# Output projection of a paged-attention block: who makes the first rests, and where the state-space functions stand

**Profile.** One profiled execution on the slowest core, in us unless ns is written; L12 is line 12 of the kernel. 1 busy time (PEld: TensorE's weight loads), 2 busy tenths in 40 slices (PEclk: granted clock), 3 DMA queues, 4 the chain that ended last, 5 costly groups with the idle time before them and its releaser, 6 DMA issues. The chain is left out here.

```text
span 1436.6 us, 30566 instructions
## 1 busy us (share of the span) xinstructions
PE 1371.1 (95%) x8311; PEld 1119.4 (78%) x8311; DVE 954.4 (66%) x2588; ACT 819.7 (57%) x2122; POOL 746.3 (52%) x970
## 2 busy tenths in 40 slices
PE   7999999989999999999999999998989998999998
PEld 5778888868788888888888888887878874656696
DVE  4688878857666766667666767666970028888537
ACT  4689989975555656565556666564322234455312
POOL 1277767774555556555555656554756642122022
PEclk9999999989999999999999999999999999999999
DMA  7543433446778788878787878873111150000341
GB/s 227 152 138 112 135 115 110 133 138 203 221 239 243 239 245 241 242 229 249 233 242 234 246 240 246 239 237 87 52 38 51 51 205 3 0 0 0 128 159 58
DMA packets 246426, 228.39 MB, mean 159 GB/s; under 512 B 29201, under 2 KB 209585, under 8 KB 244593
## 3 DMA queue, kind: packets, MB, share of 16 engines
q1 hardware_dynamic: 216080, 134.70, 32.0%
q0 software_dynamic: 30304, 93.20, 21.3%
HBM read 200.44 MB, written 27.34 MB: 159 GB/s over the span
## 5 line engine op out<-in xcount | busy, mean ns | idle before, releaser
L249 POOL DMA_INDIRECT gathered_values<-in_v,idx_now x256 | 260.5, 1017 | 115.2 <-issue 59.9
L860 DVE CUSTOM_DVE_ANT_0 wk<-psum,wk 128x544 f32<-128x544 f32 x256 | 185.5, 725 | 186.0 <-PE psum L772 178.6
L891 ACT ACTIVATE wk<-psum 128x512 f32<-128x512 f32 x256 | 152.9, 597 | 239.8 <-PE psum L778 239.8
L792 PE MATMUL psum<-wk,gathered_values 128*128 128x128 f32 x2048 | 271.2, 275 | 2.7 <-DMA gathered_values<-v_dram 1.4
L792 PEld LDWEIGHTS psum<-wk,gathered_values 128*128 128x128 f32 x2048 | 248.8, 192 | 4.4 <-DMA gathered_values<-v_dram 2.4
L414 POOL TENSOR_SCALAR roped<-raw,wk 128x128 f32<-128x128 f32 x320 | 185.4, 596 | 103.1 <-DVE raw L596 102.7
L885 ACT ACTIVATE wk<-wk,small 128x544 f32<-128x544 f32 x256 | 191.7, 749 | 29.2 <-DVE small L864 5.0
L771 PE MATMUL psum<-gathered_keys,qb 128*128 128x288 f32 x512 | 171.8, 417 | 15.4 <-DMA gathered_keys<-in_kT 7.9
L628 PE MATMUL psum<-w_high,x_high 128*128 128x512 f32 x384 | 157.4, 410 | 9.4 <-DVE w_low L537 9.4
L778 PE MATMUL psum<-ident,wk 128*128 128x128 f32 x1024 | 154.2, 273 | 1.0 <-DVE wk L840 1.0
L772 PE MATMUL psum<-gathered_keys,qb 128*128 128x256 f32 x512 | 153.1, 381 | 0.0
(11 more groups left out here) (255 smaller groups left out, 2564.1 us busy)
## 6 DMA issues: line engine op xcount, KB each, us to landing
gathered_keys<-in_kT SPq DMA_DIRECT2D x1024, 64.0 KB
q_dram<-stage_q SPq DMA_DIRECT2D x64, 256.0 KB, 2.3
qb<-q_dram POOLq DMA_DIRECT2D x64, 256.0 KB
gathered_values<-in_w SPq DMA_DIRECT2D x11, 1024.0 KB, 5.7
wo_raw<-in_wo SPq DMA_DIRECT2D x32, 256.0 KB, 2.6
big<-lag_dram SPq DMA_DIRECT2D x32, 256.0 KB, 5.2
v_dram<-stage_v SPq DMA_DIRECT2D x64, 64.0 KB, 2.1
k_dram<-stage_q SPq DMA_DIRECT2D x16, 256.0 KB, 2.4
```

Source lines behind the costliest of these rows:

```text
L249: pool.indirect_dma_start(out=value_block(m, half, k), out_offset=None, in_=t["v"].rearrange("a g k n -> (a g k) n"), in_offset=bass.Indir ...
L792: ins = nc.tensor.matmul(out_bank(j // HALF)[:, r * P:(r + 1) * P], value_block(m, slot, k)[:, r * D:(r + 1) * D], probs_t[:, j % 2, k * P ...
L860: nc.vector.tensor_tensor_reduce(out=masked[:, j % 2, :], in0=scores_bank(j), in1=mask[:, j // HK, :], scale=1.0, scalar=-3.0e38, op0=ALU. ...
L891: nc.scalar.activation(probs_t[:, j % 2, :], turned_bank(), ACT.Copy).then_inc(p_copied, 1)
```

**Starting point.**

| what | value |
| --- | --- |
| median of 3 runs | 1441.63 us (1436.58 to 1441.97) |
| profiled execution: its time, its span | 1438.34 us, 1436.6 us |
| busy over the span: PE, DVE, ACT, POOL | 95%, 66%, 57%, 52% |
| the output projection's products, first start to last start | 994.8 to 1177.4 us |
| 994 to 1006 us: busy PE, DVE, ACT, POOL | 11.24, 9.74, 4.23, 8.57 of 12 us; granted clock 0.72 |
| 1050 to 1100 us: busy PE, DVE, ACT, POOL | 45.93, 19.51, 13.05, 30.27 of 50 us; granted clock 0.97 |

**Reference program.**

```python
# L0_cond: attention over a paged cache, 32 query heads of width 128, 1024 tokens
o = jnp.einsum('bhqk,bkhd->bqhd', probs, v_all).reshape(bsz, seqlen, HQ * D)
cond = jnp.einsum('bse,de->bsd', o, Wo)          # 1024 x 4096 times 4096 x 512
# L0_cond2: a state-space convolution, used much later
dt = jnp.exp(log_dt)
A = -jnp.exp(log_A_real) + 1j * A_imag
dtA = A * dt[:, None]
P = dtA[:, :, None] * jnp.arange(length)
Cs = Cc * (jnp.exp(dtA) - 1.0) / A
K = 2.0 * jnp.einsum('hn,hnl->hl', Cs, jnp.exp(P)).real
```

**Change tried.** Three things are changed in the output projection, and none elsewhere.

- VectorE makes the rests of heads 0, 1 and 2, and GpSimd starts at head 3.
- TensorE takes head 0's 24 products in the order of the part they need: all 8 of high with high, then the 8 with the output's rest (a semaphore of its own tells of it), then the 8 with the weights' rest. All other heads keep the old order.
- In ScalarE's program the first two exponentials stand behind the split of head 3 instead of head 1, and every later function stands one head further back.

```diff
-            for h in range(2, PEELED):                 # GpSimd
+            for h in range(RING, PEELED):
                 split(h, h % 2, h % RING)
...
+            def multiply_in_order():                   # TensorE
+
+                for weights, o, ready, count in ((wo_high, out_high, high_ready, 2), (wo_high, out_low, out_low_ready, 1), (wo_low, out_high, low_ready, 1)):
+                    pe.wait_ge(ready, count)
+                    for j in range(KT):
+                        for half in range(HT):
+                            ins = nc.tensor.matmul(bank(m, j * HT + half), exact(weights[:, 0, j * P:(j + 1) * P]),
+                                                   exact(o[:, 0, half * 512:(half + 1) * 512]),
+                                                   start=weights is wo_high and o is out_high, stop=False)
+                ins.then_inc(head_done, 1)
+
+            multiply_in_order()
+            for h in range(1, PEELED):
+                multiply(h, h % RING, False, False)
...
-            for h in range(2):                         # VectorE
+            for h in range(RING):
                 dve.wait_ge(high_ready, 2 * h + 1)
-                nc.vector.tensor_tensor(exact(out_low[:, h, :]), out_t[:, h, :], out_high[:, h, :], ALU.subtract)
+                nc.vector.tensor_tensor(exact(out_low[:, h, :]), out_t[:, h, :], out_high[:, h, :], ALU.subtract).then_inc(out_low_ready, 1)
                 dve.wait_ge(high_ready, 2 * h + 2)
-                nc.vector.tensor_tensor(exact(wo_low[:, h, :]), m.wo_raw[:, h, :], wo_high[:, h, :], ALU.subtract).then_inc(low_ready, 1)
+                nc.vector.tensor_tensor(exact(wo_low[:, h, :]), m.wo_raw[:, h % 2, :], wo_high[:, h, :], ALU.subtract).then_inc(low_ready, 1)
...
             functions = {                              # ScalarE: behind which head
-                4: half_re, mag_b, mag_a    6: sh, ch    8: ang_b    9: ang_a    12: ang_a2
+                5: half_re, mag_b, mag_a    7: sh, ch    9: ang_b   10: ang_a    13: ang_a2
             }
             for h in range(PEELED):
                 split(h, h % 2, h % RING, h // 2 + 1)
-                if h == 1:
+                if h == 3:
                     act.wait_ge(ssm_in, 16 * 7)
                     nc.scalar.activation(dt, log_dt, ACT.Exp).then_inc(gen_s, 1)
                     nc.scalar.activation(a_re, log_a, ACT.Exp).then_inc(gen_s, 1)
```

More of the change, by code:

```diff
@@ L947, in project_out @@
     high_ready, low_ready = sem("high_ready"), sem("low_ready")
+    out_low_ready = sem("out_low_ready")
     head_done = sem("head_done")
@@ L999, in split @@
                 pool.wait_ge(high_ready, 2 * h + 2)
-                if isinstance(h, int) and h == 2:
-                    pool.wait_ge(low_ready, 2)
+                if isinstance(h, int) and h == RING:
+                    pool.wait_ge(low_ready, RING)
                 nc.gpsimd.tensor_tensor(exact(wo_low[:, n, :]), m.wo_raw[:, i, :], wo_high[:, n, :], ALU.subtract).then_inc(low_ready, 1)
-            for h in range(2, PEELED):
+            for h in range(RING, PEELED):
                 split(h, h % 2, h % RING)
@@ L1027, in multiply @@
                     ins.then_inc(head_done, 1)
-            for h in range(PEELED):
-                multiply(h, h % RING, h == 0, False)
+            def multiply_in_order():
[10 more added lines that the diff above has]
+                multiply(h, h % RING, False, False)
             with pe.Fori(0, LOOPS - 1) as it:
@@ L1157, in _ @@
             functions = {
[L1158 to L1162, removed]
+                5: (("half_re", th, half_re, ACT.Tanh), ("mag_b", m.fac_b, mag_b, ACT.Exp), ("mag_a", m.fac_a, mag_a, ACT.Exp)),
+                7: (("sh", sh, arg_s, ACT.Sin), ("ch", ch, arg_c, ACT.Sin)),
+                9: (("ang_b", mag_b, ang_b, ACT.Sin),),
+                10: (("ang_a", mag_a, ang_a, ACT.Sin),),
+                13: (("ang_a2", cnt_a, ang_a, ACT.Sin),),
             }
```

**Effect.** The kernel needs nearly the same time, 0.2% less.

The kernel after took 1436.70 us (median of 16 runs, 1431.30 to 1441.18) against 1439.17 us (16 runs, 1436.26 to 1444.32) for the kernel before on the same chip. The ratio is 0.998, with a 95% interval of 0.997 to 0.9989: a small gain of about 0.2%, inside the range that was forecast and within 0.5% of the kernel before, the outcome to which the prediction gave most of its chance. Ratios and intervals are taken over all runs and need not equal the quotient of two medians. Note that the executions of one kernel spread by 8 to 10 us, so a single total says little about 2 us. Stages inside a trace say more.

What follows compares the result with a forecast made beforehand. TensorE was taken to bound the kernel, with two stops in the output projection. From 1441.6 us, +0.2 (5.6 later chain start less 5.44 for the head) and -1 for the chain gave about 1440.8 us, range 1435.5 to 1445.

Steps and rivals of the forecast that it cites:

- the later start of the chain: VectorE's chain before the last sine: exponentials behind head 3 end about 1004.0 instead of 998.3, so it starts 5.6 us later.
- -5.44 us for the head: ScalarE's last function in the output projection: moved back one head, it leaves TensorE 18 heads instead of 19, worth 5.44 us.
- a shorter chain: VectorE's chain beside 11 GpSimd heads: a slightly longer free stretch at its end, allowed 1 us.
- its starting value: The time of the kernel before from which the forecast sum starts: 1441.6 us.
- the end of head 0's products: TensorE at the projection's start: head 0 finishes at about 1001.9 instead of 1003.3, saving 1.4 us.
- The 1.4 us won at the start: TensorE's first stop: high products begin at 993.36 instead of 994.76, but the gain goes into a longer second stop.
- The stop was forecast at about 5.6 us: TensorE's second stop, before head 13 in the kernel before: grows from 4.07 us to about 5.6 us.
- VectorE's third head: VectorE's rests at the projection's start: the third head costs nothing, as it fits in before the chain.

**Why the prediction was right, and where a step was off.**

The main cause of the outcome: the end of the stage (the output projection, from head 0's first rounded part to the last product) is set by the last sine, which ScalarE computes between its splits and whose argument ends VectorE's chain (68.18 us before, 67.35 us after, from the end of the second exponential to the start of this sine); the next splits stand behind it, and TensorE stops a second time until the rests of the next head are there (4.07 us before, 4.58 us after). In the change the sine came 3.44 us later (78.18 us after the projection's start, was 74.74 us) and had 5.33 us less behind it, nearly the one head of 5.44 us by which it was moved back. The sum of these two is -1.89 us of a stage of 186 us. The measured medians differ by 2.5 us, ratio 0.998 (0.997 to 0.9989). The prediction had -0.8 us and a range of 1435.5 to 1445 us; it gave the right reason, with a term that was off. Its three terms were +5.6 us for the later start of the chain, -5.44 us for the head and -1 us for a shorter chain; the traces have +4.27, -5.33 and -0.83 us, so the first was off by 1.33 us and the two others by less than 0.2 us each. The forecast of 1440.8 us as such was 4.1 us above the measured time, and 2.4 us of that is its starting value: the median of three runs was 1441.63 us, that of sixteen 1439.17 us.

- **The moved function is worth one head, 5.44 us.** Right for what is left behind the sine (5.33 us less). With only the functions' places moved, the kernel took 1435.74 us against 1438.21 us, and the stage fell by 4.0 us and not by more, as ScalarE then splits one more head before the last sine: GpSimd had 12 heads to do beside the chain in place of 11, and the chain took 71.15 us in place of 68.18. Of the two parts tried alone on the kernel before it is the only one that gains.
- **With the two exponentials behind head 3, whose split waits for head 0's products, the chain starts 5.6 us later, which takes the head's gain back.** Right in kind, too large. The chain started 4.27 us later (10.83 us after the projection's start, was 6.56 us). The term that was mis-sized is the end of head 0's products: the prediction had it 1.4 us earlier, and in the traces it is 2.51 us earlier (9.02 us after the projection's start, was 11.53 us). The first product starts 1.36 us earlier, as forecast; the rest is the clock, which was granted at half for less long. It was back at 1.00 within 4.7 us of the first product, and in the kernel before only after about 6 us.
- **The 1.4 us won at the start by the new order of head 0's products go into a longer second stop.** As a statement of what the order is worth, this step failed for this change. It is true where the exponentials stay behind head 1: with the order alone changed, the second stop grew from 4.07 to 6.78 us and the time did not move (ratio 1.0004). But the change ties the exponentials to head 0's end, so the sine follows the start. With the old order put back in the changed kernel the stage grew by 1.5 us and the second stop stayed at 4.74 us. The stop was forecast at about 5.6 us, which is 4.07 + 0.2 + 1.4 without the 1 us that the sum allows for a shorter chain; it came out at 4.58 us.
- **VectorE's third head costs nothing.** Right, and it gains nothing. With GpSimd making head 2's rests again in the changed kernel the chain took 67.31 us, against 67.35.
- **The chain still runs beside 11 GpSimd heads and may be 1 us shorter.** Right: 0.83 us. What the prediction did not say is why the count stays at 11. The function's new place brings a head in at the end, and the later exponentials leave head 2 out at the start, whichever engine makes its rests. The count of heads mattered more than the phase: two kernels with 12 heads beside the chain had chains of 71.0 and 71.2 us, five with 11 heads had 67.3 to 68.2 us. With GpSimd's subtractions for nine of these heads narrowed to 8 columns, the chain fell to 39.6 us besides a wait of 5.64 us for ScalarE, the second stop vanished and the kernel took 1427.87 us, against 1439.02 us for the kernel before on the same chip.

How one engine's subtractions stretch the other's chain is plain in the timeline of the changed kernel. A subtraction, multiplication or addition on 32 columns takes 0.19 us alone, as in the first row, and beside GpSimd it ends when GpSimd's operation ends:

```profile
1045.58 0.19 DVE L1104 TENSOR_TENSOR wk<-wk 128x32 f32<-128x32 f32 x1
...
1046.42 2.39 POOL L999 TENSOR_TENSOR out_low<-big,out_high 128x1024 fp32r<-128x1024 f32 x1 [3.16 <-ACT out_high L1166]
1046.46 2.40 DVE L1108 TENSOR_TENSOR wk<-wk 128x32 f32<-128x32 f32 x1
1048.77 1.30 POOL L1003 TENSOR_TENSOR wo_low<-wo_raw,wo_high 128x512 fp32r<-128x512 f32 x1
1048.89 1.23 DVE L1109 TENSOR_TENSOR wk<-wk 128x32 f32<-128x32 f32 x1
```

GpSimd's subtraction ends at 1048.81 and VectorE's small operation at 1048.86; the next pair ends at 1050.07 and 1050.12. The Trainium skill, "SBUF — State Buffer", section "Who interferes with whom", states that a VectorE instruction with two SBUF inputs contends with a GpSimd instruction that reads SBUF, and that the one which comes second blocks fully and is not merely slowed. These rows agree: 2.40 us for an operation that takes 0.19 us alone, with its end at GpSimd's end.

Why the gain is so small: the three parts do not add. The places alone give -4.0 us of stage. With the new order of head 0's products added, the sine comes at the same distance (77.65 us and 77.63 us): TensorE only comes earlier to the same wait, stops for 5.24 us and not 1.68 us, and is granted half clock behind it, and the stage is 2.75 us longer. These are one trace each, and the ratios to the kernel before, 0.9995 (0.9983 to 1.0007) and 0.9977 (0.9964 to 0.999), overlap. With the exponentials then put behind head 3 and head 2's rests given to VectorE, the chain starts 4.18 us later but is 3.65 us shorter, with 11 heads beside it and not 12, so the sine comes only 0.53 us later. The stage is 0.7 us shorter all the same, 184.08 us, through less time at half clock behind the stop, and that differs from run to run. The exponentials' move by itself was not tried.

**What to carry to other kernels.**

Find out who sets the release of the last stop before you shorten the way to it: work that starts earlier but meets the same wait wins nothing, and may lose a little when a lower clock is granted behind the longer stop. Where one engine's long chain of small dependent steps runs beside another engine's wide operations, count those operations and not the chain's work; here each GpSimd head of 3.7 us cost the chain about 3 us (67.35 us with 11 heads, 39.6 us with nine of them narrowed). Judge parts of a change together as well as alone, because moving the functions back by a head, all but the exponentials, took more off the stage by itself (4.0 us) than the whole change (1.9 us), though the ratios of the full times, 0.9977 and 0.998, can't tell these two apart.

**What the runs showed of the hardware that was not expected.**

- **The same stop had different clock costs.** All of the kernels with the new order stop for 2.55 us before head 0 and then make 8 products at once. These took 2.99 us in the kernel after, 3.44 us with the order alone changed and 3.53 us with head 2's rests back on GpSimd, all at least partly at half clock (1.2 GHz). They took 2.12 us with GpSimd's subtractions narrowed and 2.11 us with the order and the functions' places changed but the exponentials left behind head 1, both at full clock (2.4 GHz): over the first 1.7 us the granted clock was 0.50 in the third of these five and 1.00 in the last. Here are the rows of these two:

```profile
992.29 3.53 PE L1036 MATMUL psum<-out_high,wo_high 128*128 128x512 f32 x8 [2.55 <-ACT wo_high L1168]
```

```profile
992.46 2.11 PE L1036 MATMUL psum<-out_high,wo_high 128*128 128x512 f32 x8 [2.55 <-ACT wo_high L1168]
```

- **Behind the second stop as well.** From the first product behind it to the stage's end, time beyond 5.44 us a head was 0.28 us after a stop of 1.68 us, 1.77 us after 4.07 us, 1.89 us after 4.58 us and 1.84 us after 4.74 us, but 3.07 us after 4.54 us in another kernel, 3.07 us after 5.24 us and 2.96 us after 6.78 us. So differences of 1 us between stages with such stops should not be read as the work of an edit.
- **The stretching goes both ways.** With GpSimd's subtraction narrowed to 8 columns, 0.20 us alone, it took 1.24 us when it met a wide operation of VectorE:

```profile
1016.92 1.23 DVE L196 SCALAR_TENSOR_TENSOR wk<-wk 128x1024 f32<-128x1024 f32 x1
1016.97 1.24 POOL L1005 TENSOR_TENSOR wo_low<-wo_raw,wo_high 128x8 fp32r<-128x8 f32 x1
```
